# Block 0's attention stage: head rows and their turned lanes ahead of pair rows, pair lanes, sines and the spread of angles

## The edit

For block 0 alone the order on TensorE and ScalarE becomes: eight head rows, the turned head lanes, query squares and placed values, eight pair rows, five pair lanes, sines, spread, then the output gates as before. VectorE's four instructions on the angles move from the middle of the late layernorms to behind the key products. The squares of the keys and queries of block 0 get other places, since the pair rows now overwrite the old one. The other blocks keep their order.

```diff
--- before.py
+++ after.py
@@ -248,7 +248,9 @@
         qk_sq = region[:, 0:2 * HD * P].rearrange("p (s t i) -> p s t i", s=2, i=HD)
 
         during = Space(att.at)
-        pred = during.take(2 * PART * CK * HD * (HD + 1)).rearrange("p (c t j i) -> p c t j i", t=CK, j=HD, i=HD + 1)
+        pred_space = during.take(2 * PART * CK * HD * (HD + 1))
+        first_k_sq = pred_space[:, 0:HD * P].rearrange("p (t i) -> p t i", i=HD)
+        pred = pred_space.rearrange("p (c t j i) -> p c t j i", t=CK, j=HD, i=HD + 1)
         outer = during.take(HD * HD * (CK + 1)).rearrange("p (x s) -> p x s", s=CK + 1)
 
         post = Space(during.at)
@@ -571,26 +573,12 @@
 
                 pe.wait_ge(xnT_ready, 2 * (n + 1))
                 pe.wait_ge(halo_ready, n + 1)
-                u = 2
-                for b in range(B):
+                def pair_row(b, u):
                     pe.wait_ge(turn_free, U + u + 1)
                     pe.matmul(bank(U + u)[:, 0:PAIRS], xnT[:, b, KT - 1:], first_w[:, 0:PAIRS],
                               start=True, stop=True).then_inc(turned, 1)
...
+
+                def head_row(b, u):
                     pe.wait_ge(turn_free, U + u + 1)
                     out_ps = bank(U + u)
                     for j in reversed(range(KT)):
@@ -599,20 +587,58 @@
                                   start=(j == KT - 1), stop=False)
                     pe.matmul(out_ps[:, 0:SECOND], tap_in[:, :], second_b[:, :],
                               start=False, stop=True).then_inc(turned, 1)
...
+                def pair_lanes(k, u, rows):
+                    pe.wait_ge(ctrl_ready, CTRL * n + rows)
+                    lane_group(u, [pairs(PAIR_ORDER[k], bb) for bb in range(BB)])
+
+                def head_lanes(u, rows):
+                    pe.wait_ge(ctrl_ready, CTRL * n + rows)
+                    for g in range(len(HEAD_ORDER)):
+                        if g == LANES_AT:
+                            lane_group(u, [heads(3 * HD), heads(3 * HD + 1)])
+                            u += 1
+                        r0 = 4 * HEAD_ORDER[g]
+                        lane_group(u, [heads(r0 + r) for r in range(4)])
                         u += 1
 
-                pe.wait_ge(ctrl_ready, CTRL * n + 2 * B)
-                for g in range(len(HEAD_ORDER)):
-                    if g == LANES_AT:
-                        lane_group(u, [heads(3 * HD), heads(3 * HD + 1)])
+                u = 2
+                if n == 0:
+                    for b in range(B):
+                        head_row(b, u + b)
+                    u += B
+                    head_lanes(u, B)
+                    u += len(HEAD_ORDER) + 1
+                    for b in range(B):
+                        pair_row(b, u + b)
+                    u += B
+                    for k in range(PAIR_ROWS):
+                        pair_lanes(k, u + k, 2 * B)
+                    u += PAIR_ROWS
+                else:
+                    for b in range(B):
+                        pair_row(b, u + b)
+                    u += B
+                    for b in range(B):
+                        head_row(b, u)
                         u += 1
-                    r0 = 4 * HEAD_ORDER[g]
-                    lane_group(u, [heads(r0 + r) for r in range(4)])
-                    u += 1
+                        if b < PAIR_ROWS:
+                            pair_lanes(b, u, B)
+                            u += 1
+                    head_lanes(u, 2 * B)
+                    u += len(HEAD_ORDER) + 1
 
                 for half in range(2):
                     pe.wait_ge(turn_free, U + u + 1)
@@ -629,7 +655,7 @@
                     for i in range(HD):
                         pe.matmul(bank(U + u)[:, 0:P], ident, qk_sq[:, 1, :, i], start=(i == 0), stop=(i == HD - 1))
                 for i in range(HD):
-                    last = pe.matmul(bank(U + u)[:, P:2 * P], qk_sq[:, 0, :, i], ident,
+                    last = pe.matmul(bank(U + u)[:, P:2 * P], (qk_sq[:, 0] if n else reads)[:, :, i], ident,
                                      start=(i == 0), stop=(i == HD - 1))
                 last.then_inc(turned, 1)
                 u += 1
@@ -848,12 +874,17 @@
                     act.wait_ge(ctrl_ready, CTRL * n + count)
                     act.sem_inc(turn_free, 1)
 
-                for b in range(B):
+                def pair_row(b, u, rows):
                     act.wait_ge(turned, U + u + 1)
                     act.activation(pair_rows[:, :, b, :], src(U + u, 0, 4)[:, 0:PAIRS].rearrange(
                         "p (r m) -> p r m", m=NPAIR), ACT.Copy).then_inc(ctrl_ready, 1)
-                    evicted(b + 1)
-                    u += 1
+                    evicted(rows)
+
+                def head_row(b, u, rows):
+                    act.wait_ge(turned, U + u + 1)
+                    act.activation(head_rows[:, :, b, :], src(U + u, 0, 4)[:, 0:SECOND].rearrange(
+                        "p (r h) -> p r h", h=H), ACT.Copy).then_inc(ctrl_ready, 1)
+                    evicted(rows)
 
                 def pair_lanes(k, u):
                     act.wait_ge(turned, U + u + 1)
@@ -875,54 +906,64 @@
                         act.activation(to[:, c * BB * P:(c + 1) * BB * P], src(U + u, 0, 4), func,
                                        bias=lc[:, bias + c:bias + c + 1]).then_inc(turn_free, 1)
 
-                for b in range(B):
-                    act.wait_ge(turned, U + u + 1)
...
+                def head_lanes(u):
+                    for g in range(len(HEAD_ORDER)):
+                        if g == LANES_AT:
+                            if first:
+                                act.activation(first_k_sq, k_t, ACT.Square).then_inc(k_squared, 1)
+                            act.wait_ge(turned, U + u + 1)
+                            act.activation(decay[:, 0, 1:], src(U + u, 0, 1), ACT.Sigmoid)
+                            act.activation(beta[:, :], src(U + u, 1, 2), ACT.Sigmoid).then_inc(lanes_in, 1)
+                            act.wait_ge(lanes_in, n + 1)
+                            act.sem_inc(turn_free, 1)
+                            u += 1
+                            if first:
+                                act.wait_ge(k_summed, 1)
+                                act.activation(key_root[:, :], read_norms[:, :], ACT.Sqrt, bias=eps_norm).then_inc(k_std, 1)
+                        s3, i4 = HEAD_ORDER[g] // 2, slice(4 * (g % 2), 4 * (g % 2) + 4)
+                        act.wait_ge(turned, U + u + 1)
+                        to = v_rows[:, i4, :] if s3 == 2 else qk_rows[:, s3, :, i4].rearrange("p t i -> p i t")
+                        act.activation(to, src(U + u, 0, 4).rearrange("p (i t) -> p i t", t=P),
+                                       ACT.Silu).then_inc(heads_in, 1)
+                        act.wait_ge(heads_in, len(HEAD_ORDER) * n + g + 1)
+                        act.sem_inc(turn_free, 1)
                         u += 1
-                    if first:
-                        if b == 5:
-                            sin_cos(0)
+
+                if first:
+                    for b in range(B):
+                        head_row(b, u + b, b + 1)
                         if b == 6:
                             act.wait_ge(late_sums, 1)
                             act.activation(rstats[:, 3, B:], rstats[:, 2, B:], ACT.Sqrt, bias=eps_ln,
                                            scale=1.0 / D).then_inc(late_std, 1)
-                        if b >= 6:
-                            spread(0, b - 6, first=True)
-                    if not first:
+                    u += B
+                    head_lanes(u)
+                    u += len(HEAD_ORDER) + 1
+                    query_squares(reads)
+                    place_values(0)
+                    for b in range(B):
+                        pair_row(b, u + b, B + b + 1)
+                    u += B
+                    for k in range(PAIR_ROWS):
+                        pair_lanes(k, u + k)
+                    u += PAIR_ROWS
+                    sin_cos(0)
+                    for c in range(2):
+                        spread(0, c, first=True)
+                else:
+                    for b in range(B):
+                        pair_row(b, u + b, b + 1)
+                    u += B
+                    for b in range(B):
+                        head_row(b, u, B + b + 1)
+                        u += 1
+                        if b < PAIR_ROWS:
+                            pair_lanes(b, u)
+                            u += 1
                         recurrence_side(n - 1, b)
...
                     act.wait_ge(q_state_ready, n)
...
+                    head_lanes(u)
+                    u += len(HEAD_ORDER) + 1
                     recurrence_side(n - 1, B)
                 if n >= 2:
 
@@ -965,8 +1006,8 @@
                     last = act.activation(part[:, r, c, :], sin_a, ACT.Copy, scale=w_other)
                 last.then_inc(sincos_ready, 1)
 
-            def query_squares():
```

(30 more changed lines are left out.)

## The program it belongs to

```python
ctrl = hidden @ W_ctrl + b_ctrl            # hidden: layernorm of x
ug_in, ang_in, cand_in, q_in, k_in, v_in, a_in, be_in, og_in = parts
q, k, v = (heads(_dwconv_silu(t, w)) for ...)   # causal convolution of 4 taps, then silu
q, k    = l2norm(q), l2norm(k)
upd, cand = sigmoid(ug_in), silu(cand_in)
cos_a, sin_a = cos(ang_in), sin(ang_in)
alpha, beta, gate = sigmoid(a_in), sigmoid(be_in), sigmoid(og_in)

def step(carry, x):
    vp = einsum('bpi,pij->bpj', vec.reshape(b, D // 2, 2), W_block)
    rot = stack([x1 * ca - x2 * sa, x1 * sa + x2 * ca])
    vec_new = u * rot + r * c                    # "rotation", r = 1 - u
    pred = einsum('bhij,bhi->bhj', St, kt)
    delta = vt - pred
    S_new = at * St + bt * (kt[..., None] * delta[..., None, :])   # "recurrence"
    read = einsum('bhij,bhi->bhj', S_new, qt)
m, vread = rmsnorm(reads), rmsnorm(vec_states)
return (concatenate([m, vread]) @ W_out + b_out) * gate
```

## Baseline

| what | us |
|---|---|
| median of three runs | 1222.78 (1222.1 to 1225.92) |
| the profiled execution's own time | 1226.91 |
| its span | 1224.8 |
| busy: TensorE, VectorE, GpSimd, ScalarE | 839.9, 850.0, 694.1, 472.4 |
| block 0: transposed input complete in SBUF | 305.2 |
| block 0: pair rows on TensorE | 305.19 to 312.75 |
| block 0: one pair lane on ScalarE, and one table load | 0.69, 1.28 |
| block 0: query squares; placed values, on ScalarE | 1.06; 2.04 |
| block 0: the two sines on ScalarE | 339.45 to 340.69 |
| block 0: spread of angles, eight instructions on ScalarE | 344.67 to 350.30 |
| VectorE's angles, four instructions | 323.63 to 326.23 |
| block 1's stage: first turn on TensorE | 375.35 |

### Its profile

One profiled execution on the slowest core, in us unless ns is written; L12 is line 12 of the kernel. 1 busy time (PEld: TensorE's weight loads), 2 busy tenths in 40 slices (PEclk: granted clock), 3 DMA queues, 4 the chain that ended last, 5 costly groups with the idle time before them and its releaser, 6 DMA issues.

```text
span 1224.8 us, 19200 instructions
## 1 busy us (share of the span) xinstructions
PE 839.9 (69%) x5196; PEld 696.5 (57%) x5197; DVE 850.0 (69%) x1784; ACT 472.4 (39%) x874; POOL 694.1 (57%) x939
## 2 busy tenths in 40 slices
PE   6279999993969870697428972502057379999990
PEld 6179999993435460444424451302036279999990
DVE  5765555565649979996599839997925865556553
ACT  3654444442474542245412443101113654444440
POOL 2036777661059845989269852998420047777750
PEclk9989999996968865697756965655655589999996
DMA  8101111113000000000000000000005101111115
GB/s 343 69 22 45 47 47 47 45 43 116 33 35 17 1 1 0 7 11 1 1 0 1 1 0 1 1 0 0 0 1 206 69 28 47 47 47 47 47 37 212
DMA packets 16213, 52.80 MB, mean 43 GB/s; under 512 B 5464, under 2 KB 5856, under 8 KB 15392
## 3 DMA queue, kind: packets, MB, share of 16 engines
q1 hardware_dynamic: 7072, 33.57, 7.0%
q0 software_dynamic: 9088, 18.63, 5.0%
HBM read 35.53 MB, written 16.65 MB: 43 GB/s over the span
## 4 chain that ended last, share of the span: by engine, by line
PE 57%; DVE 21%; ACT 8%; POOL 7%; issue 5%; DMA 2%; SPq 0%; DVEq 0%; ACTq 0%; POOLq 0%; PEldq 0%
PE gate_up_ps L538 21%; PE xt_eo_ps L548 10%; PE turn L598 7%; DVE arena L1448 3%; PE turn L478 2%; PE turn L600 2%; PE turn L577 2%; DVE arena L1484 2%; DVE gate_up_ps L1490 2%; PE turn L496 2%; ACT arena L918 1%; POOL arena L1666 1%; PE turn L621 1%; PE xt_eo_ps L525 1%; PE turn L619 1%
## 5 line engine op out<-in xcount | busy, mean ns | idle before, releaser
L538 PE MATMUL gate_up_ps<-arena 128*128 128x128 f32 x2272 | 281.1, 278 | 0.0
L538 PEld LDWEIGHTS gate_up_ps<-arena 128*128 128x128 f32 x2272 | 269.2, 195 | 0.0
L1616 POOL DMA_INDIRECT arena<-xn_dram,token_of x142 | 140.9, 992 | 192.2 <-DVE token_of L1221 147.9
L1625 POOL DMA_INDIRECT y_dram<-arena,dest_of x142 | 143.3, 1009 | 87.2 <-issue 54.5
L548 PE MATMUL xt_eo_ps<-arena 128*128 x1136 | 150.3, 276 | 1.3 <-DVE arena L1256 1.3
L804 ACT ACTIVATE arena<-gate_up_ps 128x512 f32<-128x512 f32 x142 | 84.8, 597 | 168.5 <-PE gate_up_ps L538 168.5
L1733 POOL TENSOR_TENSOR arena<-states,arena 128x512 f32<-128x512 f32 x64 | 81.0, 1266 | 119.1 <-ACT arena L1055 59.8
L548 PEld LDWEIGHTS xt_eo_ps<-arena 128*128 128x128 f32 x1136 | 138.3, 192 | 1.7 <-issue 1.7
L1247 DVE TENSOR_TENSOR arena<-arena,gate_up_ps 128x512 f32<-128x512 f32 x142 | 97.6, 687 | 56.0 <-ACT arena L804 33.6
L1263 DVE COPY arena<-arena 128x512 f32 x142 | 61.1, 431 | 77.6 <-issue 76.6
L810 ACT ACTIVATE arena<-arena 128x512 f32 x142 | 89.6, 631 | 58.4 <-PE gate_up_ps L538 57.0
(11 more groups left out here) (253 smaller groups left out, 1626.6 us busy)
## 6 DMA issues: line engine op xcount, KB each, us to landing
arena<-y_dram SPq DMA_DIRECT2D x16, 512.0 KB, 4.9
xn_dram<-arena SPq DMA_DIRECT2D x10, 512.0 KB, 2.6
arena<-gate_wt SPq DMA_DIRECT2D x2, 2048.0 KB, 10.6
arena<-up_wt SPq DMA_DIRECT2D x2, 2048.0 KB, 15.0
arena<-down_wt SPq DMA_DIRECT2D x2, 2048.0 KB, 19.4
arena<-xn_dram,token_of POOLq DMA_INDIRECT x142, 2.6
y_dram<-arena,dest_of POOLq DMA_INDIRECT x142, 2.3
X<-hidden SPq DMA_DIRECT2D x4, 512.0 KB, 6.1
```

The lines of the kernel that those rows point to most:

```text
L538: last = pe.matmul(ps[:, k % 2, c * P:(c + 1) * P], weights[:, k % 2, c * P:(c + 1) * P], xsT[:, k % 2, :], start=True, stop=True)
L1616: pool.indirect_dma_start(out=rows[:, k, :], out_offset=None, in_=xn_dram, in_offset=bass.IndirectOffsetOnAxis(ap=token_of[:, j:j + 1], ax ...
L1625: pool.indirect_dma_start(out=y_dram, out_offset=bass.IndirectOffsetOnAxis(ap=dest_of[:, j:j + 1], axis=0), in_=eo[:, j % STORES, :], in_o ...
```

## Forecast, written ahead of the run

GpSimd's rotation, starting 26 us later, was to hold up VectorE; the norms move from 451.34 to 466.5 us, and this delay of 15 us reaches the end: 1237 us forecast, between 1229 and 1242.

## Timing with the edit

Change in run time: +1.4%.

The changed kernel takes 1241.12 us (median of four runs, 1240.06 to 1242.17) against 1222.99 us before (1222.1 to 1225.92): ratio 1.0144, interval 1.0123 to 1.0165, so 15 to 20 us slower. The two profiled executions, 1242.08 and 1226.91 us long, lie 15.2 us apart, and their spans, 1239.9 and 1224.8 us, 15.1 us.

The account below looks back on a forecast made before the run.

Parts of the forecast that it names:

- ScalarE's line: Block 0's stage: head rows done about 338, head lanes 352, then squares through spread in a line, ending near 377 us.
- From the spread to the sum: GpSimd's rotation in block 0: starts 26 us later, first term product at about 454.7 us, VectorE's norms at 466.5.
- the earlier recurrence: VectorE in block 0: recurrence starts some 8 us earlier, reaches its first sum near 424 us, stands there until 454.7.
- The sum: Delay at the rotation's norms in block 0: VectorE goes on at 466.5 instead of 451.34 us, 15 us later.
- The second path: Block 1's stage on TensorE and ScalarE: starts about 7 us later, but is not the last to end.
- The prediction's other side: Spread over by 361 us: GpSimd would not hold up VectorE; earlier recurrence gives up to 7 us, 1216 us; faster 0.05.

## Review

### Why the prediction was right, and where it was off

**Main cause.** The change made the kernel 18 us slower by the medians (15.1 us by the profiled spans) because block 0's angles now stand last in ScalarE's line: GpSimd's rotation starts at 376.73 us instead of 350.45, and VectorE, which had not waited there, stands 25.96 us at the first sum of GpSimd's term products, at step 18 of the recurrence. Two runs show it. With 21.6 us of filler ahead of the rotation in the old kernel and nothing else changed, VectorE stood 17.60 us at the same sum, and the time rose from 1225.1 to 1237.3 us. With the rotation of the changed kernel made 13.5 us shorter, the wait fell to 12.41 us and the time to 1229.1.

**ScalarE's line.** It was forecast that head lanes would end at 352, and that squares, values, pair rows, pair lanes, sines and spread would then follow one another up to 377. They ended at 351.9 and 376.6 us, 26.3 us later than before. Ahead of the angles there are now 13.8 us of head lanes (338.1 to 351.9) and 2.9 us of squares and values, and the 9.3 us of pair lanes and sines (362.2 to 371.6) stand uncovered; before, they lay in ScalarE's idle time beside the head rows, ahead of seven of which it waited 1.5 to 3.4 us for TensorE. The spread stands behind them whole, 5.0 us, where 2.7 us of it came behind the last head row before. The first head row, with TensorE at the low clock (granted clock 0.50 from 305 to 310 us), took 6.2 us instead of 3.7; the 2.6 us forecast for this were 2.5. Against that, five of the eight head rows, those that a pair lane's turn had followed on TensorE, fell from 4.45 to 3.72 us, 3.6 us in all. Two of the five in TensorE's timeline of the kernel before, each with the pair lane's turn (L584) behind it:

```profile
326.10 2.90 PE L598 MATMUL turn<-second_w,xnT 128*128 128x416 f32 x8
328.93 0.96 PE L600 MATMUL turn<-second_b,tap_in 4*128 4x416 f32 x2
329.82 0.66 PE L584 MATMUL turn<-lc,arena 128*128 128x128 f32 x4
330.54 2.90 PE L598 MATMUL turn<-second_w,xnT 128*128 128x416 f32 x8
333.37 0.96 PE L600 MATMUL turn<-second_b,tap_in 4*128 4x416 f32 x2
334.26 0.66 PE L584 MATMUL turn<-lc,arena 128*128 128x128 f32 x4
```

**From the spread to the sum.** It was forecast that the first term product would be there at 454.7 and the norms would be reached at 466.5; measured were 454.4 and 466.33 us. The chain from the rotation's start to the first term product is GpSimd's alone (77.8 us before, 77.7 after), so it moved whole.

**The step that missed: the earlier recurrence.** It was said that the recurrence would start some 8 us earlier and reach the first sum near 424. It started 3.1 us earlier (386.47 against 389.55) and was ready at 428.5. The keys did come early: their squares reach VectorE 12.2 us earlier, and it scales the keys 16.0 us earlier (348.19 against 364.19). But VectorE copies the halo only after all pair and head rows have been evicted, and the pair rows are now last: it waited 9.76 us, until 362.33. It then has the angles to do as well, 2.5 us that lay ahead of the keys before, and the copy of the first addends took 2.23 us instead of 0.72. The time hangs on none of it, as VectorE stood at the sum anyway.

**The size.** The sum gave 15 us on the path, and the two traces 15.0 us at the norms and 15.1 us at the end. The forecast of 1237 us lies 4.1 us under the measured 1241.12, which is 0.9 us below the upper end of its range. The profiled execution before took 1226.91 us, 4 us over its median of 1222.78, and the difference was added to the median; executions of the kernel before lay between 1221.2 and 1227.7 us in a later series of 15. By the interval the change costs 15 to 20 us; what the medians show beyond 15.2 is not explained by these traces. The mean granted clock of the executions goes some way. Nine of the later series lie at 0.786 to 0.792 with a median of 1226.0 us, and the four of the changed kernel lie at 0.785 to 0.790, 15.1 us above. Five others, at 0.796 and 0.797, took 1221.2 to 1221.8 us. But one at 0.798 took 1226.5 us and the profiled one, at 0.797, 1226.9, so the clock does not sort them all, and the cause stays open. The path to the norms was sized rightly; that 1241 still lay in the range is owed to the range's width.

**The second path.** The norms also wait for block 1's stage on TensorE and ScalarE, which was forecast about 7 us late and not the last to end. Its first input came 7.3 us late. With the rotation made shorter this path did become the last: VectorE waited 6.10 us at the norms, and 4.0 us (3.6 to 7.1 by the interval) more than before remained, with the norms 3.6 us later and that stage's first input 3.9 us later than before. So taking the rotation's delay away alone would not have won the change.

**Was the earlier head path worth anything?** No: before, VectorE waited 7.91 us at the norms, so a recurrence that starts earlier only waits longer there. The prediction's other side, up to 7 us gained (1216 us) if the spread came early enough, left this wait out. Putting the sums behind the norms in the changed kernel showed it: the wait at the norms grew to 20.42 us, of which 3.4 us are sums that had stood ahead of it.

### What to carry to other kernels

Before work is put ahead in an in-order queue, ask for each thing that it pushes back which engine starts from it and how long that engine's own chain is: here 77.8 us of GpSimd's work hung on the spread with 3.4 us to spare at its first reader, while the recurrence that was brought forward had 7.9 us of waiting ahead of it. And work that fills an engine's idle time is nearly free only where it lies: pair lanes and sines lengthened the head rows by 3.6 us when they lay beside them, and cost 9.3 us behind them.

### What the runs showed that was not expected

**The clock differs between executions at the same place.** In the changed kernel TensorE does little while ScalarE evicts the head lanes (4.87 us busy of 12), and its clock fell to 1.2 GHz (granted clock 0.50 from 350 to 355 us). In the changed kernel's profile it stayed there for most of the pair rows that follow; in the kernel with the group steps of block 0's rotation replaced by a fill, whose program is the same up to that place, it was back at 2.4 GHz. TensorE's timelines, first the changed kernel, then the one with the shorter rotation:

```profile
355.25 6.50 PE L578 MATMUL turn<-first_w,xnT 128*128 128x320 f32 x12 [1.81 <-ACTq L875]
```

```profile
353.68 4.12 PE L578 MATMUL turn<-first_w,xnT 128*128 128x320 f32 x12 [1.81 <-ACTq L875]
```

The busy time by stretches has the granted clock (column PEclk) beside them, again first the changed kernel, then the one with the shorter rotation:

```profile
core 0: us, PE busy (x) PEld busy (x) DVE busy (x) ACT busy (x) POOL busy (x), PEclk, DMA share, GB/s
355.00:362.00 7.00, 6.50 (x12) 3.67 (x12) 0.00 (x0) 2.98 (x8) 0.00 (x0) 0.55 0.00 1
```

```profile
353.00:358.50 5.50, 4.26 (x14) 1.96 (x15) 0.12 (x1) 3.65 (x9) 0.00 (x0) 1.00 0.01 1
```

This is 2.4 us on the path to the rotation, which one execution pays and another does not; in the profile of the kernel with block 0's first sums put behind the norms the 12 instructions took 6.44 us. The Trainium skill, "TensorE: Matmul & The Clock Gate", part 1, says that the point at which the clock rises varies from run to run of the same kernel; the first two traces agree, with 6.50 against 4.12 us.

**Three of VectorE's products are faster where GpSimd rests.** Three small products of decays (L1327 to L1329 before, L1365 to L1367 after) took 5.4 us while GpSimd was in the rotation and 0.8 us after the change, when GpSimd had not begun. One of them in VectorE's timeline, the kernel before, then the changed one:

```profile
357.72 2.31 DVE L1328 TENSOR_TENSOR decay<-decay 128x127 f32<-128x127 f32 x1
```

```profile
345.00 0.29 DVE L1366 TENSOR_TENSOR decay<-decay 128x127 f32<-128x127 f32 x1
```

The Trainium skill, "SBUF — State Buffer", section "Who interferes with whom", says that a VectorE instruction with two inputs in SBUF contends with a GpSimd instruction that reads SBUF, and in its "Summary: rules for kernel authors" that the second of the two to issue waits until the first has finished. The trace agrees: 2.31 us is about the length of one of GpSimd's instructions there (2.35), and the product ends at 360.03 us, just behind a GpSimd instruction that ends at 359.88. The 4.6 us saved went into the wait for the halo.
